# A two-layer sequence kernel: label values in a tile of their own, MLP weights split by quarters, and a new hand-written order at both ends

## The chip, the cores and the metric

The kernel runs as one program on one core of one Trainium2 chip. The metric is the device time of one execution in microseconds. The engines work side by side, each in the order of its own instruction list, and meet only at semaphores: TensorE (PE), VectorE (DVE), ScalarE (ACT), GpSimd (POOL) and SyncE (SP), which issues most of the DMAs.

## What is computed

Eight batches of 256 tokens with 256 features go through two layers. The first is an attention over 20 keys in two directions with 16 heads, the second a state-space layer (S5) and an MLP, both with modulation from a condition. Cut to its core:

```python
# layer 1, for each batch
self_feat = concat([v, q_exp]) @ W_self.T + b_self      # q_exp is 0 where a row of v sums to 0
for d in range(2):
    aff = (self_feat @ Wq[d].T + bq[d]) . (kv @ Wk[d].T + bk[d]) / 4   # 16 heads, 20 keys
    w = softmax(where(cond > 0, aff, NEG) + label_bias)
    output += (w @ kv) @ Wout[d] + bout[d]
y = v + relu(self_feat + output)
# layer 2, for each batch
u = modulate(ln(y)); xs = scan(Lam_bar, B_bar @ u)      # 256 steps in time
y2 = y + gate_a * (2 * real(C @ xs) + D * u)
out = y2 + gate_f * (gelu(modulate(ln(y2)) @ W1 + b1) @ W2 + b2)
```

## The kernel before

All large products are made in three passes, high times high, high times low and low times high part (`three`, lines 858 to 860), so each operand has a high part from ACT and a low part from DVE or POOL.

The work of a batch is in three stages: A, attention (`rowsums`, `features`, `condition_part`, `queries`, `additive`, `scores`, `own_features`, `prob_transposes`, `attend`); B, S5 (`ln_transposes(u, 0)`, `s5_in`, `scan`, `s5_out`, `gated`, `s5_transposes`, `s5_residual`, `ln_transposes(u, 1)`); C, the MLP (`mlp_up` and `mlp_down`, each in four quarters, and `mlp_transposes`). One turn interleaves A of batch `ua`, B of `ub = ua - 1` and C of `uc = ua - 2`. Before the first turn comes a written-out start with all weights, the keys and values, A(0), A(1) and B(0). Then come six turns, a seventh with only B(7) and C(6) (`turn_bc`), and an eighth with only C(7) (`turn_c`). The order on every engine is written out by hand.

The values of the keys, projected through the output weights and with their bias added, are `vo`: 4 batches by 20 rows in each of two halves. They are spread over partitions by way of DRAM: SP stores each batch eight times over (`copies_of_values`, line 381) and loads it back in six strips (`value_rows`, line 375), into `vo_rows`. POOL masks one batch of it into `vbd` (`value_blocks`, line 496) for `attend`. `vo` is no tile of its own: it lies in `ln`, which `normalize` writes. The first batch is stored and loaded alone, the other seven together:

```python
vo = ln[0:GR, :].rearrange("p n t f -> p n (t f)")
...
for b in range(1, B):
    copies_of_values(b)
load_xT(2)
sp.wait_ge(vo_stored, 16 * B)
value_rows(1, B, vo_rest)
...
def normalize(u, n):
    v = (y, y2)[n]
    if u == 0 and n == 0:
        dve.wait_ge(vo_stored, 16 * B)
    dve.wait_ge(rstd_s[n], u + 1)
```

The MLP weights are split whole: `high_part` on ACT (line 781), `low_part` of `w1` on DVE (line 1417) and of `w2` on POOL (line 614). ACT needs another table for Exp than for Gelu; a switch is an ACT_TABLE_LOAD.

## Time and profile before

| | us |
|---|---|
| median of 3 runs | 281.63 (281.59 to 282.11) |
| the profiled execution, its own time | 282.09 |
| its span, first to last instruction | 280.2 |
| PE busy | 246.9 (88%) |
| DVE, ACT, POOL busy | 200.8, 167.3, 103.3 |
| mean granted clock of PE | 0.967 |

The span is what the trace covers; 1.9 us of the profiled time lie outside it. "Busy" is the sum over an engine's instructions. The granted clock is the share of full speed that PE was given: 1.00 is 2.4 GHz and 0.50 is 1.2 GHz, and a value in between is a stretch with some of each.

### The profile page before, as it was taken

The numbers are of one execution on the slowest core, as the hardware profiler recorded it, in microseconds if no ns is written. First come the engines' busy times: TensorE is split into PE (matmuls) and PEld (weight loads), VectorE is DVE, ScalarE is ACT, GpSimd is POOL, SyncE is SP. The second block draws the span as 40 slices with busy tenths as digits, with TensorE's granted clock in tenths as the row PEclk, the third lists the DMA queues.
The fourth block names the chain that finished last, engine by engine and source line by source line (L and its number), as shares of the span: only waits on it lengthen the run. The fifth ranks groups of instructions, "written<-read, shape, count | busy, mean of one in ns | idle before, by whom it ended". The sixth has DMA issues, their size and how long they took to land.

```text
span 280.2 us, 5073 instructions
## 1 busy us (share of the span) xinstructions
PE 246.9 (88%) x1854; PEld 233.4 (83%) x1854; DVE 200.8 (72%) x427; ACT 167.3 (60%) x308; POOL 103.3 (37%) x175
## 2 busy tenths in 40 slices
PE   0889989364899999999999999999999999698894
PEld 0686979354789899999999999999899999697694
DVE  0568787579488958895989598958895798647430
ACT  2039454330488775877686678667865875472481
POOL 5745850623541264126313631463056305210100
PEclk9999997975999999999999999999999999979999
DMA  5995297493130006000500150015002000010001
GB/s 141 390 429 190 41 304 251 144 262 121 40 105 3 2 1 182 4 2 16 167 3 0 40 144 5 0 37 147 3 0 55 23 0 2 1 40 0 7 31 40
DMA packets 21403, 23.64 MB, mean 84 GB/s; under 512 B 12082, under 2 KB 16691, under 8 KB 20995
## 3 DMA queue, kind: packets, MB, share of 16 engines
q1 hardware_dynamic: 20416, 22.34, 25.9%
q10 hardware_dynamic: 962, 0.98, 1.2%
q8 instruction: 15, 0.25, 0.4%
q14 instruction: 10, 0.07, 0.1%
HBM read 18.30 MB, written 4.72 MB: 82 GB/s over the span
## 4 chain that ended last, share of the span: by engine, by line
PE 62%; DVE 19%; DMA 7%; SPq 6%; ACT 3%; issue 3%; ACTq 0%; POOL 0%; DVEq 0%
PE ps L858 13%; PE ps L859 11%; PE ps L860 11%; PE ps L982 6%; DMA vo<-ln 5%; PE ps L995 3%; PE ps L953 3%; PE ps L1004 2%; DMA stage<-in_wselfq 2%; SPq L368 2%; DVE bu L1320 2%; DVE bu L1330 2%; SPq L381 2%; DVE soft L1277 2%; DVE z L1325 2%
## 5 line engine op out<-in xcount | busy, mean ns | idle before, releaser
L501 POOL TENSOR_TENSOR soft<-soft,srec 128x640 f32<-128x640 f32 x16 | 20.4, 1278 | 67.2 <-DVE srec L1285 67.1
L858 PE MATMUL ps<-m_h,w_h 128*128 128x256 f32 x128 | 38.6, 302 | 2.7 <-DVE m_l L1352 2.7
L858 PE MATMUL ps<-gl_h,w_h 128*128 128x256 f32 x128 | 37.4, 292 | 1.8 <-DVE soft L1277 1.1
L860 PE MATMUL ps<-m_h,w_l 128*128 128x256 f32 x128 | 36.3, 283 | 0.0
L859 PE MATMUL ps<-m_l,w_h 128*128 128x256 f32 x128 | 36.2, 283 | 0.0
L860 PE MATMUL ps<-gl_h,w_l 128*128 128x256 f32 x128 | 36.2, 283 | 0.0
L859 PE MATMUL ps<-gl_l,w_h 128*128 128x256 f32 x128 | 36.2, 282 | 0.0
L720 ACT ACTIVATE late<-ps,small 128x256 f32<-128x256 f32 x64 | 26.7, 471 | 12.9 <-PE ps L860 12.9
L858 PEld LDWEIGHTS ps<-gl_h,w_h 128*128 128x128 f32 x128 | 24.4, 191 | 4.3 <-DVE soft L1277 3.1
L858 PEld LDWEIGHTS ps<-m_h,w_h 128*128 128x128 f32 x128 | 24.6, 192 | 3.3 <-issue 3.1
L1357 DVE TENSOR_TENSOR gl_l<-late,gl_h 128x512 fp32r<-128x512 f32 x32 | 21.4, 686 | 7.0 <-ACT gl_h L723 7.0
L859 PEld LDWEIGHTS ps<-m_l,w_h 128*128 128x128 f32 x128 | 24.6, 192 | 0.2
L860 PEld LDWEIGHTS ps<-m_h,w_l 128*128 128x128 f32 x128 | 24.6, 192 | 0.0
L859 PEld LDWEIGHTS ps<-gl_l,w_h 128*128 128x128 f32 x128 | 24.5, 191 | 0.0
L860 PEld LDWEIGHTS ps<-gl_h,w_l 128*128 128x128 f32 x128 | 24.4, 191 | 0.0
L687 ACT ACTIVATE pT<-ps 128x640 f32<-128x640 f32 x16 | 11.3, 704 | 21.4 <-PE ps L953 21.4
L940 PE MATMUL ps<-kbd,qT 128*128 128x160 f32 x128 | 23.4, 309 | 0.0
L982 PE MATMUL ps<-vbd,pT 128*128 128x112 f32 (+1 forms) x160 | 21.9, 288 | 1.2 <-ACT pT L687 1.2
L982 PEld LDWEIGHTS ps<-vbd,pT 128*128 128x128 f32 x160 | 20.6, 204 | 1.6 <-ACT pT L687 1.0
L723 ACT ACTIVATE gl_h<-late 128x512 fp32r<-128x512 f32 x32 | 20.2, 632 | 1.0
L940 PEld LDWEIGHTS ps<-kbd,qT 128*128 128x128 f32 x128 | 20.5, 198 | 0.0
L536 POOL TENSOR_TENSOR gdu<-uT,cur_a 128x512 f32<-128x512 f32 x8 | 9.1, 1138 | 28.9 <-ACT uT L695 28.9
(205 smaller groups left out, 703.8 us busy)
## 6 DMA issues: line engine op xcount, KB each, us to landing
adj<-in_adj SPq DMA_DIRECT2D x8, 440.0 KB, 3.4
vo<-ln SPq DMA_DIRECT2D x8, 320.0 KB
xT<-in_xT SPq DMA_DIRECT2D x8, 256.0 KB, 3.6
late<-in_wmod SPq DMA_DIRECT2D x1, 2048.0 KB, 11.1
x<-in_x SPq DMA_DIRECT2D x8, 256.0 KB, 4.0
stage<-in_w SPq DMA_DIRECT2D x2, 1024.0 KB, 6.4
out<-res SPq DMA_DIRECT2D x8, 256.0 KB, 3.7
vo_rows<-vo SPq DMA_DIRECT2D x4, 392.0 KB, 5.2
```

The lines of the kernel that those rows point to most:

```text
L501: pool.tensor_tensor(soft[:, t], soft[:, t], srec[:, t].unsqueeze(2).broadcast_to([P, D * H, M]), ALU.mult).then_inc(probs_ready, 1)
L536: pool.tensor_tensor(gdu[:], uT[:], cur_a[:, 6:6 + KT].unsqueeze(2).broadcast_to([P, KT, N]), ALU.mult)\
L687: act.activation(pT[:, t], ps[:, PROB:PROB + 2].rearrange("p b n -> p (b n)")[:, 0:NC * P], ACT.Copy)\
L720: act.activation(gl[:, k], bank((PROB, B7)[q % 2], 2, N)[:, k % 2], ACT.Gelu_apprx_tanh, bias=b12[:, k:k + 1]).then_inc(gelu_s, 1)
L723: act.activation(gl_h[:, 2 * q:2 * q + 2], gl[:, 2 * q:2 * q + 2], ACT.Copy).then_inc(gl_hs, 1)
L858: pe.matmul(out, wh, xh, start=first, stop=False, skip_group_check=True)
L859: pe.matmul(out, wh, xl, start=False, stop=False, skip_group_check=True)
L860: return pe.matmul(out, wl, xh, start=False, stop=last, skip_group_check=True)
L940: last = pe.matmul(out[:, k * HB * M:(k + 1) * HB * M], qT[:, d, k, rows_t], kbd[:, u % 2, d, k].rearrange("p h m -> p (h m)"), start=Fals ...
L953: last = pe.transpose(ps[:, PROB + c // 4, c % 4 * P:(c % 4 + 1) * P], soft[:, t].rearrange("p h m -> p (h m)")[:, c * P:(c + 1) * P], ident)
L982: last = pe.matmul(out, pT[:, t, c * P:(c + 1) * P], values, start=False, stop=t == NT - 1 and c == NC - 1, skip_group_check=True)
L1357: dve.tensor_tensor(gl_l[:, two], gl[:, two], f32(gl_h[:, two]), ALU.subtract).then_inc(gl_ls, 1)
```

## The change

1. `vo` becomes a tile of its own (`label_values`), and `normalize` no longer waits for the stores. `vo_rows` shrinks from eight batches to two, and each batch is stored and loaded by itself, in the turn ahead of its use.
2. `w1` and `w2` are still loaded whole, but split into high and low parts by quarters, and `mlp_up` and `mlp_down` of batch 0 wait for their own quarter.
3. The order inside a turn is changed on every engine.
4. The start, the first turn (2, 1, 0) and the last turn (7, 6, 5) with what follows are written out one by one; `turn_bc` and `turn_c` go, and B(7) is woven into the end of C(5) and into C(6).
5. ACT issues its first DMAs in another order: `cri`, `lbias`, `small`, `rows`, `condT`, then `wselfq`; `bout_rows` and `bri` come later than before.

```diff
-        vo_rows = sb("vo_rows", [P, B, CHUNK_AT[NC]])
+        vo_rows = sb("vo_rows", [P, 2, CHUNK_AT[NC]])
-        vo = ln[0:GR, :].rearrange("p n t f -> p n (t f)")
+        vo = sb("label_values", [GR, B // GB, D * F])
...
+            def value_rows(b):
+
+                sp.wait_ge(vo_stored, 16 * (b + 1))
+                if b >= 2:
+                    sp.wait_ge(vbd_ready, b - 1)
...
             def normalize(u, n):
                 v = (y, y2)[n]
-                if u == 0 and n == 0:
-                    dve.wait_ge(vo_stored, 16 * B)
...
+            def low_quarter(name, q):
+                whole, part_h, part_l = split[name]
+                dve.wait_ge(high[name], q + 1)
+                dve.tensor_tensor(quarter(name, part_l, q), quarter(name, whole, q), f32(quarter(name, part_h, q)),
+                                  ALU.subtract).then_inc(low[name], 1)
...
@@ POOL, turn @@
-                take_mlp_params(ub)
+                label_weights(ua)
+                rstd_of(ub, 0)
                 take_s5_params(ub)
-                label_weights(ua)
-                take_gate(uc)
-                rstd_of(ub, 0)
+                x_parts(un)
+                value_blocks(ua)
                 skip_term(ub)
                 probabilities(ua, 0)
-                value_blocks(ua)
+                take_gate(uc)
                 probabilities(ua, 1)
                 rstd_of(ub, 1)
+                take_mlp_params(ub)
@@ ACT, start @@
             own_keys()
+            high_part("wq")
+            tokens_high(1)
             keys(0)
             keys(1)
+            act.dma_start(bout_rows[:], dram["bout"].broadcast_to([GR, D * F])).then_inc(s_bout, 16)
             features_high(0)
-            high_part("wq")
-            tokens_high(1)
+            turn_tables()
             label_float(0)
-            turn_tables()
@@ PE, turn @@
                 rowsums(ua)
+                mlp_up(uc, 0)
                 features(ua)
-                mlp_up(uc, 0)
                 condition_part(ua)
                 mlp_up(uc, 1)
+                ln_transposes(ub, 0)
                 queries(ua, 0)
-                ln_transposes(ub, 0)
+                s5_in(ub)
                 queries(ua, 1)
                 additive(ua)
-                s5_in(ub)
                 mlp_up(uc, 2)
                 scores(ua, 0)
-                mlp_up(uc, 3)
                 scores(ua, 1)
                 s5_out(ub)
                 mlp_down(uc, 0, ua)
+                mlp_up(uc, 3)
+                own_features(ua)
+                s5_transposes(ub)
                 mlp_down(uc, 1, ua)
+                prob_transposes(ua, 0)
                 mlp_down(uc, 2, ua)
-                s5_transposes(ub)
-                prob_transposes(ua, 0)
-                own_features(ua)
                 mlp_down(uc, 3, ua)
                 prob_transposes(ua, 1)
+                ln_transposes(ub, 1)
+                mlp_transposes(uc)
                 attend(ua, 0)
-                ln_transposes(ub, 1)
                 attend(ua, 1)
-                mlp_transposes(uc)
@@ PE, from the end of the last turn @@
+            attend(7, 1)
+            ln_transposes(6, 1)
+            mlp_down(5, 2, 7)
+            mlp_down(5, 3, 7)
+            ln_transposes(7, 0)
+            mlp_transposes(5)
+            s5_in(7)
+            mlp_up(6, 0)
+            mlp_up(6, 1)
+            mlp_up(6, 2)
+            s5_out(7)
+            mlp_up(6, 3)
+            s5_transposes(7)
+            mlp_down(6, 0, None)
+            mlp_down(6, 1, None)
+            ln_transposes(7, 1)
+            mlp_down(6, 2, None)
+            mlp_down(6, 3, None)
+            mlp_transposes(6)
```

The first place is the start. On SP, before, these rows stand from the loads of `w1` and `w2` on; the seven stores come in a row, and the strips of seven batches after them.

```order
L392 DMA stage<-in_w1 128x2048
L392 DMA stage<-in_w2 128x2048
L381 DMA vo<-ln 20x8x512 x7
L351 DMA xT<-in_xT 128x512
L375 DMA vo_rows<-vo 128x7x112 x2
```

The same place on SP in the change:

```order
L393 DMA stage<-in_w1 128x2048
L393 DMA stage<-in_w2 128x2048
L382 DMA vo<-label_values 20x8x512
L348 DMA xT<-in_xT 128x512
L375 DMA vo_rows<-vo 128x112
```

One store and its strips stand where seven stood, and the other six batches follow later. On DVE, in the start of the change, the input weights of S5 (`bt`, `bw`) now stand ahead of the first `shift` (`smax`, `soft`) of batch 0:

```order
L1552 TENSOR_TENSOR label_values<-ps,bout_rows 80x512 x2
L1374 TENSOR_SCALAR masked<-count 128x80
L1376 TENSOR_REDUCE vbias<-weighed 128x80
L1379 SCALAR_TENSOR_TENSOR addv<-vbias,lbias,masked 128x80
L1384 CAST addn<-addv 128x4x20
L1386 TENSOR_TENSOR addn<-addv,addn 128x4x20
L1358 TENSOR_SCALAR nz<-ps,const 64x256
L1605 TENSOR_SCALAR bt<-bri,sc 128x256
L1606 TENSOR_SCALAR bt<-bri,sc 128x256
L1607 TENSOR_TENSOR bw<-bt 128x256
L1394 TENSOR_REDUCE smax<-ps 128x32
L1396 TENSOR_TENSOR soft<-ps,smax 128x640
```

Before, the same three stood behind both shifts, both sums and `features_low(1)`:

```order
L1285 RECIPROCAL srec<-ssum 128x32
L1244 TENSOR_TENSOR sf_l<-ps,sf_h 128x512
L1506 TENSOR_SCALAR bt<-bri,sc 128x256
L1507 TENSOR_SCALAR bt<-bri,sc 128x256
L1508 TENSOR_TENSOR bw<-bt 128x256
```

The second place is the border of two turns on POOL, before: behind the second `rstd` come `x_parts` (`x_l`), the two parameter copies and then `label_weights` (`weighed`).

```order
L509 TENSOR_TENSOR rstd<-veps,half 128x2
L470 TENSOR_TENSOR x_l<-xT,x_h 128x512
L524 COPY cur_f<-par_f 128x4
L516 COPY cur_a<-par_a 128x8
L477 TENSOR_TENSOR weighed<-weighed,lbias 128x880
```

The same border in the change:

```order
L511 TENSOR_TENSOR rstd<-veps,half 128x2
L526 COPY cur_f<-par_f 128x4
L480 TENSOR_TENSOR weighed<-weighed,lbias 128x880
L509 TENSOR_TENSOR veps<-mv,eps 128x2
L511 TENSOR_TENSOR rstd<-veps,half 128x2
L518 COPY cur_a<-par_a 128x8
L473 TENSOR_TENSOR x_l<-xT,x_h 128x512
```

`weighed` now follows almost at once behind the `rstd` for which `normalize(ub, 1)` on DVE waits. The third place is the end, on DVE, before, from `residual(7)` (`y`) on: the normalized rows (`ln`) of batch 7 come behind `mlp_low(6)` (`m_l`) and `result(5)` (`res`).

```order
L1291 SCALAR_TENSOR_TENSOR y<-ps,x 128x512
L1298 BN_STATS st<-y 128x6 x2
L1304 BN_AGGR mv<-st 128x2 x2
L1352 TENSOR_TENSOR m_l<-mt,m_h 128x256 x2
L1362 TENSOR_TENSOR res<-ps,y2_kept 128x512
L1312 TENSOR_SCALAR ln<-y,mv,rstd 128x256 x2
L1357 TENSOR_TENSOR gl_l<-late,gl_h 128x512
L1318 TENSOR_TENSOR bu<-ps,rot 128x256
```

In the change:

```order
L1410 SCALAR_TENSOR_TENSOR y<-ps,x 128x512
L1417 BN_STATS st<-y 128x6 x2
L1423 BN_AGGR mv<-st 128x2 x2
L1429 TENSOR_SCALAR ln<-y,mv,rstd 128x256 x2
L1479 TENSOR_TENSOR res<-ps,y_kept 128x512
L1469 TENSOR_TENSOR m_l<-mt,m_h 128x256 x2
L1435 TENSOR_TENSOR bu<-ps,rot 128x256
L1437 TENSOR_TENSOR bu<-ps,turn_sin 64x256 x2
```

`normalize(7, 0)` now stands directly behind its statistics, and the scan's first step (`bu`) directly behind `m_l`. On PE, `attend(7)` has moved ahead of the last two quarters of `mlp_down(5)`, as the diff shows.

## Rows read from the trace of the kernel before

**Rows 1.** The page: busy time, share of the span and instructions of each engine.

```profile
PE 246.9 (88%) x1854; PEld 233.4 (83%) x1854; DVE 200.8 (72%) x427; ACT 167.3 (60%) x308; POOL 103.3 (37%) x175
```

**Rows 2.** Who PE waited for: us in total, times, longest.

```profile
PE ps L1012 <- DVE late L1333: 5.4, 2, 5.2
PE ps L995 <- DVE ln L1312: 4.4, 2, 3.9
PE ps L858 <- DVE m_l L1352: 2.7, 2, 2.2
```

**Rows 3.** Stretches: length, busy PE, PEld, DVE, ACT, POOL, then PE's clock, DMA share, GB/s.

```profile
57.00:76.00 19.00, 12.56 (x65) 11.22 (x66) 13.08 (x28) 5.13 (x8) 6.85 (x7) 0.73 0.59 138
131.92:159.36 27.44, 27.11 (x221) 26.31 (x220) 22.29 (x49) 19.87 (x38) 10.39 (x13) 1.00 0.16 48
241.26:264.00 22.74, 18.14 (x123) 16.20 (x121) 14.38 (x34) 10.90 (x23) 3.43 (x9) 0.92 0.04 12
```

**Rows 4.** PE by stretch around the end: length, busy, clock, DMA share, GB/s.

```profile
244.80:248.00 3.20, 3.20 (x17) 0.50 0.24 82
```

**Rows 5.** Chain that ended last, 35 to 60 us: start, length, what.

```profile
41.39 12.75 DMA vo<-ln
54.17 2.70 DVE ln L1312
```

**Rows 6.** POOL in order of time: start, length, line, operation.

```profile
23.73 1.92 POOL L477 TENSOR_TENSOR weighed<-weighed,lbias 128x880 f32<-128x880 f32 x1 [5.35 <-ACT weighed L657]
...
33.14 1.92 POOL L477 TENSOR_TENSOR weighed<-weighed,lbias 128x880 f32<-128x880 f32 x1
...
52.21 4.50 POOL L614 TENSOR_TENSOR w_l<-stage,w_h 128x2048 fp32r<-128x2048 f32 x1
...
236.34 1.28 POOL L501 TENSOR_TENSOR soft<-soft,srec 128x640 f32<-128x640 f32 x1
```

**Rows 7.** DVE in order of time.

```profile
24.67 1.04 DVE L1255 TENSOR_SCALAR masked<-count 128x80 f32<-128x80 f32 x1
...
32.59 0.82 DVE L1275 TENSOR_REDUCE smax<-ps 128x32 f32<-128x640 f32 x1 [1.59 <-PE ps L940]
33.45 0.82 DVE L1277 TENSOR_TENSOR soft<-ps,smax 128x640 f32<-128x640 f32 x1
...
39.55 0.55 DVE L1506 TENSOR_SCALAR bt<-bri,sc 128x256 f32<-128x256 f32 x1
...
40.52 0.43 DVE L1508 TENSOR_TENSOR bw<-bt 128x256 f32<-128x256 f32 x1
...
44.11 0.20 DVE L1255 TENSOR_SCALAR masked<-count 128x80 f32<-128x80 f32 x1
...
45.89 0.24 DVE L1267 TENSOR_TENSOR addn<-addv,addn 128x80 fp32r<-128x80 f32 x1
...
47.23 0.69 DVE L1291 SCALAR_TENSOR_TENSOR y<-ps,x 128x512 f32<-128x512 f32 x1 [1.09 <-PE ps L982]
...
62.30 0.41 DVE L1318 TENSOR_TENSOR bu<-ps,rot 128x256 f32<-128x256 f32 x1
...
66.20 0.42 DVE L1333 TENSOR_TENSOR late<-bu 128x256 f32<-128x256 f32 x1
...
259.80 0.73 DVE L1312 TENSOR_SCALAR ln<-late,mv,rstd 128x256 f32<-128x256 f32 x2 [1.08 <-POOL rstd L509]
```

**Rows 8.** PE in order of time.

```profile
24.30 0.39 PE L858 MATMUL ps<-sf_h,wq_h 128*128 128x256 f32 x1
...
75.50 0.60 PE L995 MATMUL ps<-const,ln 128*128 128x128 f32 x4
...
78.68 0.36 PE L858 MATMUL ps<-m_h,w_h 128*128 128x256 f32 x1 [0.56 <-DVE m_l L1352]
```

**Rows 9.** ACT in order of time.

```profile
229.70 1.28 ACT L683 ACT_TABLE_LOAD   x1
230.99 0.74 ACT L683 ACTIVATE soft<-soft 128x640 f32<-128x640 f32 x1
```

More of the change, by code:

```diff
@@ L440, in _ @@
             key_blocks(B - 1)
+            copies_of_values(B - 1)
+            value_rows(B - 1)
             load_x(B - 1)
@@ L781, in high_part, with high_quarter @@
                 act.activation(part_h[:], whole[:], ACT.Copy).then_inc(high[name], 1)
+            def high_quarter(name, q):
+                whole, part_h, _ = split[name]
+                act.wait_ge(loaded[name], 16)
+                act.activation(quarter(name, part_h, q), quarter(name, whole, q), ACT.Copy).then_inc(high[name], 1)
             def own_keys():
@@ new lines, in _ @@
+            high_quarter("w2", 3)
+            features_full(2)
+            s5_input(1)
+            tokens_high(3)
+            gelus(0, 0)
+            queries(2, 0)
+            queries(2, 1)
+            additive(2)
+            gelus(0, 1)
+            exponentials(2, 0)
+            gelus(0, 2)
+            exponentials(2, 1)
+            gelus(0, 3)
+            transposed(2, 0)
+            mlp_output(0)
+            transposed(2, 1)
+            mlp_input(1)
+            label_float(3)
@@ new lines, in _ @@
+            all_turns(turn)
+            gelus(5, 0)
+            features_high(7)
+            s5_input(6)
+            features_full(7)
+            gelus(5, 1)
+            queries(7, 0)
+            queries(7, 1)
+            load_gelu_table(6)
+            additive(7)
+            gelus(5, 2)
+            keep_y2(5)
+            exponentials(7, 0)
+            exponentials(7, 1)
+            gelus(5, 3)
+            transposed(7, 0)
+            transposed(7, 1)
+            mlp_input(6)
+            mlp_output(5)
@@ new lines, in _ @@
+            condition_part(2)
+            additive(2)
+            mlp_up(0, 0)
+            ln_transposes(1, 0)
+            queries(2, 0)
+            s5_in(1)
+            queries(2, 1)
+            mlp_up(0, 1)
+            scores(2, 0)
+            mlp_up(0, 2)
+            s5_out(1)
+            scores(2, 1)
+            mlp_up(0, 3)
+            s5_transposes(1)
+            mlp_down(0, 0, 2)
+            own_features(2)
+            mlp_down(0, 1, 2)
+            prob_transposes(2, 0)
@@ new lines, in _ @@
+            mlp_down(0, 2, 2)
+            mlp_down(0, 3, 2)
+            prob_transposes(2, 1)
+            ln_transposes(1, 1)
+            attend(2, 0)
+            attend(2, 1)
+            mlp_transposes(0)
+            all_turns(turn)
+            rowsums(7)
+            mlp_up(5, 0)
+            features(7)
+            condition_part(7)
+            ln_transposes(6, 0)
+            mlp_up(5, 1)
+            s5_in(6)
+            queries(7, 0)
+            queries(7, 1)
+            additive(7)
@@ new lines, in _ @@
+            mlp_up(5, 2)
+            scores(7, 0)
+            scores(7, 1)
+            mlp_up(5, 3)
+            s5_out(6)
+            mlp_down(5, 0, 7)
+            own_features(7)
+            s5_transposes(6)
+            prob_transposes(7, 0)
+            mlp_down(5, 1, 7)
+            prob_transposes(7, 1)
+            attend(7, 0)
+            attend(7, 1)
[4 more added lines that the diff above has]
+            mlp_transposes(5)
@@ L1234, in _ @@
+            mlp_down(7, 1, None)
+            mlp_down(7, 2, None)
+            mlp_down(7, 3, None)
+            mlp_transposes(7)
         @block.vector
```

392 lines of the change are left out of this document (224 added, 168 removed).

## Prediction, made before the change was run

> **What bounds the kernel now.** I read the page first: PE is busy for 246.9 of 280.2 us and no other engine comes near it [rows 1]. So the question is where PE is not at work, or works slowly, and the stretches of the trace answer it [rows 3]. A steady turn takes 27.44 us and PE is busy for 27.11 of them at full clock: there PE is the bound, and no order of the same work can give more than about 0.3 us a turn. The two ends are another matter. From 57 to 76 us PE is busy for 12.56 of 19.00 at a mean clock of 0.73; from 241.26 to 264.00 for 18.14 of 22.74 at 0.92. Who PE waited for names the same places: 5.4 us for the scan's output (`late`, line 1333), 4.4 for `ln` and 2.7 for `m_l` [rows 2]. The chain of waits says why the wait for `ln` is there: 12.75 us of the stores of `vo` out of `ln`'s own bytes, and then a `normalize` instruction that takes 2.70 [rows 5], where two of them take 0.73 elsewhere [rows 7]. The view of POOL shows what that second part is: the low part of `w2` ran from 52.21 to 56.71, and the first of the two `normalize` instructions ended with it [rows 6].
>
> **What the change takes out and puts in.** All times are on the clock of the profiled execution; I walk the new order with the durations of the old one.
>
> The very start gets later. `tokens_high(1)` now stands ahead of the copies of the keys and waits for the features of batch 0, and `features_low(0)` stands behind the signed sines, so behind a table load of 1.28 [rows 9]. My walk has `features_high(0)` end near 22.8, the sines near 24.8, and three DVE instructions of at most 0.69 behind them: `queries(0, 0)` begins at 26.5, not 24.30 [rows 8]. `wselfq`, for which PE's first matmul waits, has `cri` and `small` ahead of it now; the walk has 0.7 us for that, a guess between nothing and 1.5, and most of it hides behind the steps just named.
>
> The first `shift` gets later still. POOL's run from `weighed(0)` to the end of the input scales took 33.14 - 23.73 = 9.4 us [rows 6]. It now begins behind the sines and `label_float(0)`, near 25.8, and ends at 35.2. `s5_weights` waits for it on DVE and now stands ahead of `shift(0, 0)`; it takes 40.95 - 39.55 = 1.4 [rows 7]. So `shift(0, 0)` begins at 36.6 instead of 32.59: 4.0 us lost. That is the price of this step, and nothing covers it, since `sums`, POOL's probabilities and `attend(0)` all queue behind.
>
> From there to `residual(0)` it was 47.23 - 32.59 = 14.6 us [rows 7]. Quarters of `w1_h` and `w1_l` replace whole ones in that stretch, and the queries of batch 1 fill PE between the transposes. I walk 13.1 (14.6 if the quarters bring nothing), which puts `residual(0)` at 49.7. Its end, statistics and the way by POOL (0.69, about 1.0, and 1.08 as DVE waited for `rstd` at 258.7 [rows 7]) give 52.5; `shift(1, 0)` stands ahead, and `normalize(0, 0)` runs from 53.4 to 54.1. There are no stores to wait for, and `w2` is not being split at that moment. The transposes that began at 57.00 begin at 54.2: 2.8 us gained, net of the 4.0 lost.
>
> From those transposes to `ln_transposes(0, 1)` it was 75.50 - 57.00 = 18.5 us [rows 7, 8]. New: 2.8 for `sums(1, 0)` and `shift(1, 1)`, the scan 66.62 - 62.30 = 4.3 [rows 7], 5.4 for `s5_out`, `gated`, transposes, residual, statistics; then `label_biases(2)`, 46.13 - 44.11 = 2.0, which is new here and hides the 1.08 of `rstd`; then 0.73. That is 15.2. Out of the chain are `scores(1, 1)` ahead of `s5_in`, and `own_features` and `prob_transposes` between `s5_out` and `s5_transposes`. `ln_transposes(0, 1)` comes at 69.4, and the first `mlp_up` the same 3.2 behind it as before (75.50 to 78.68 [rows 8]): 72.6. A quarter of the low part of `w2` (4.50 / 4 = 1.1 [rows 6]) may stand in DVE's way at `m_l`; I add 0.8 and take 73.4 against 78.68. **Gain of the start: 5.3 us**, between 2.5 (PE at half clock through the chain, `residual(0)` at 51.2) and 6.5.
>
> The rest of the first turn: the same work. Two more table loads (2 x 1.28 [rows 9]) fall on ACT, which is busy for 19.87 of 27.44 [rows 3], and my walk finds PE ahead of none of them. 0. The page "ScalarE: Activation LUTs" of the Trainium skill, section "What ACT_TABLE_LOAD costs", puts a switch at about 2.66 us, with a drain of 1.38 behind the load. By it the two would be 5.3 us instead of 2.6, the third and fourth quarter of `mlp_down` would wait for their Gelu, and the forecast would be some 1.4 us higher, an estimate: 273.7. The trace shows no such drain: the Exp began 0.01 us behind the load's end [rows 9].
>
> The four steady turns: I laid the new order out with the old durations and came to 27.2 to 27.7 us, against 27.44. New small waits appear (`s5_transposes` for `gated`, 0.25) and old ones go. 0, with -1 to +1.5 in all. The new DMAs, seven batches of six strips in place of one batch and one of seven, run in turns in which the DMA share is 0.16 [rows 3]; SP has time for them. 0.
>
> The end: from 241.26 to 264.00 PE did B(7) and C(6) in 22.74 us, busy for 18.14 [rows 3]; 3.20 of these were at 0.50 clock [rows 4], so the work is 18.14 - 1.6 = 16.5 us at full clock. In the new order S5 of batch 7 begins under `mlp_down(5)`, its scan (4.3) lies under three quarters of `mlp_up(6)`, and its statistics under `mlp_down(6)`. Waits that stay: `m_l(6)` behind `result(5)`, 0.9; `ln_transposes(7, 1)` for POOL's `rstd`, 0.7; `ff_copied`, 0.2. 18.3 us. **Gain of the end: 4.4**, less 0.4 for a wait in the last turn itself, where `attend(7)` has less cover: 4.0. Bounds: 6.2 (no wait at all) and 2.0 (half the old waits stay, and the clock falls again).
>
> The sum: 282.09 - 5.3 - 4.0 = 272.8 for a profiled execution. The median of the runs shown is 0.46 below the profiled one, so 272.3.
>
> **The rivals.**
>
> Only the end pays. If the late `shift(0, 0)` is not made good, because `value_rows(1)` lands behind the loads of `w1` and `w2` and POOL's `value_blocks(1)` now stands ahead of the `rstd` of `normalize(0, 0)`, that step comes near 57 as before. For it: SP issues that row of DMAs only near 45 to 48 us. Against: `attend(0)` ends no sooner than that anyway. Time: 281.6 - 4.0 = 277.6, or 276.5 if a third of the chain's 3.3 (18.5 - 15.2) is kept.
>
> The steady turns get denser. The waits of 0.3 a turn go, and the ends reach their good bounds: 281.6 - 6.5 - 5.5 - 1.2 = 268.4. Against: my walk finds waits of its own.
>
> DVE and POOL shut each other out, and the change ends slower. The rows: `masked` at 24.67 took 1.04, where the same took 0.20 at 44.11, and ended 0.06 behind POOL's `weighed` [rows 6, 7]; the `normalize` of 2.70 ended with `w2`'s low part in the same way [rows 5, 6]. New in each turn: `weighed` (1.92 [rows 6]), by my walk, starts 0.15 us behind the `rstd` for which `normalize(ub, 1)` waits. If POOL gets in between the two `normalize` instructions, `ln_transposes(ub, 1)`, `mlp_transposes` and `attend`, which stand behind it on PE, come up to 1.9 later. A second place is `gelu_low(uc, 2)`, which now meets `probabilities(ua, 1)` (1.28 [rows 6]): together up to 3.2 a turn, five times, 16 us: 281.6 - 9.3 + 16 = 288. It decides from 9.3 / 5 = 1.9 a turn on. At the first place alone, in half its size: 281.6 - 9.3 + 5 = 277. Against: DVE is there first by 0.1 us in both. In "SBUF — State Buffer" the Trainium skill says that the port pair of the two is an exclusive lock for the whole instruction, also for a DVE instruction with two SBUF inputs. The trace agrees for the one-input instructions above; for two inputs, the second place, no row before shows DVE waiting.
>
> **How the numbers follow.** Both ends pay: 0.52, 269 to 275.5. Only the end: 0.17, 276 to 278. Denser: 0.12, 267 to 269. The lock at one place: 0.12, 275 to 280. The lock at both, slower: 0.04. Nothing, gains and new waits in balance: 0.03. The range of 268 to 278 leaves out the slower case, the balance, and parts of the lock and of the dense case, about 0.18. Within 0.2% is what a measurement of this kernel can tell from no change. Faster 0.94, same 0.02, slower 0.04.
>
> **What the new profile would show.** `shift(0, 0)` near 36.6, `normalize(0, 0)` near 53.4 in 0.8 us, no wait for a store of `vo`, the first `mlp_up` near 73.4, five turns of 27.2 to 27.7, and 18 us where there were 22.7. I am wrong if a steady turn is over 28.5 (look at the length of `normalize` and of `gelu_low`), if POOL waits long for `vo_rows` in the start, or if the clock falls at the end.

## The result, and the profile after

The changed kernel takes 278.67 us (median of 4 runs, 276.88 to 279.12) against 281.61 for the kernel before: a ratio of 0.9874, 95% interval 0.9844 to 0.9904. It is 1.3% faster where 3.3% was forecast, and 0.7 us above the range. The profiled execution, the longest of the four, took 279.12 us with a span of 277.3; before, 282.09 and 280.2.

The page's busy line and PE's waits of the changed kernel, which answer to [rows 1, 2]:

```profile
PE 246.3 (89%) x1854; PEld 231.7 (84%) x1854; DVE 210.4 (76%) x430; ACT 173.8 (63%) x317; POOL 103.7 (37%) x178
```

```profile
PE ps L1178 <- DMA stage<-in_wselfq: 9.7, 1, 9.7
PE ps L1063 <- DVE ln L1429: 6.1, 8, 0.9
PE ps L1080 <- DVE late L1450: 3.9, 1, 3.9
...
PE ps L924 <- DVE m_l L1469: 0.9, 2, 0.6
```

PE is busy as before. The waits for `late` and `m_l` are shorter, but that for `ln` has grown from 4.4 us in 2 places to 6.1 in 8, and DVE is busy for 9.6 us more with three instructions more: some of its instructions take longer. The starts of the row sums (line 941) of the first steady turn and of turn (7, 6, 5), and three stretches of the changed kernel (the last steady turn, B(7) with C(6), and C(7)), give the places (columns as in [rows 3]):

```profile
103.92 0.36 PE L941 MATMUL ps<-x_h,ones_r 128*128 128x256 f32 x1
...
216.09 0.36 PE L941 MATMUL ps<-x_h,ones_r 128*128 128x256 f32 x1
```

```profile
188.27:216.32 28.05, 27.11 (x221) 26.21 (x220) 24.07 (x48) 20.18 (x37) 10.36 (x13) 1.00 0.19 44
...
243.90:261.50 17.60, 15.66 (x118) 14.38 (x118) 12.82 (x27) 9.84 (x21) 2.78 (x6) 1.00 0.05 16
261.50:277.30 15.80, 12.31 (x101) 11.63 (x99) 4.15 (x6) 7.20 (x15) 0.00 (x0) 0.97 0.10 35
```

Before, the same two row sums began at 104.26 and 213.98. So start and first turn together gained 0.34 us where 5.3 was forecast; the four steady turns take 28.04 us each (216.09 - 103.92 = 112.17, by 4) instead of 27.43 and lose 2.45, where 0 was forecast; and from 216.09 to the end it is 61.2 instead of 66.2 us, 5.0 gained where 4.0 was forecast. 0.34 - 2.45 + 5.0 = 2.9, the difference of the spans. The stretch B(7), C(6) is 17.60 us at full clock instead of 22.74 at 0.92 [rows 3].

What a steady turn has lost to is seen in the last of them, first on POOL, then DVE, then PE:

```profile
181.96 0.69 POOL L511 TENSOR_TENSOR rstd<-veps,half 128x2 f32<-128x2 f32 x1
182.59 0.19 POOL L526 COPY cur_f<-par_f 128x4 f32<-128x4 f32 x1
182.74 1.92 POOL L480 TENSOR_TENSOR weighed<-weighed,lbias 128x880 f32<-128x880 f32 x1
```

```profile
182.68 2.44 DVE L1429 TENSOR_SCALAR ln<-late,mv,rstd 128x256 f32<-128x256 f32 x2
184.72 0.40 DVE L1429 TENSOR_SCALAR ln<-late,mv,rstd 128x256 f32<-128x256 f32 x1
```

```profile
184.85 0.33 PE L1063 MATMUL ps<-const,ln 128*128 128x128 f32 x1 [0.93 <-DVE ln L1429]
```

`normalize(ub, 1)` is two instructions; the first DVE row shows both together, the second row the second of them alone. They take 0.73 us elsewhere and end here 0.46 us behind POOL's `weighed`, and PE waits for them: the rival of the prediction, at its first place. At its second place DVE came through in the steady turns, and POOL took longer (1.59 us instead of 1.28):

```profile
178.84 0.63 DVE L1474 TENSOR_TENSOR gl_l<-late,gl_h 128x512 fp32r<-128x512 f32 x1
```

```profile
179.01 1.59 POOL L503 TENSOR_TENSOR soft<-soft,srec 128x640 f32<-128x640 f32 x1 [0.41 <-DVE srec L1404]
```

The kernel before also had a long product right behind that `rstd`, `x_l`. It did no harm, since POOL had to wait for ACT's high part first, and `normalize` (183.71 to 184.44) was done by then:

```profile
185.05 1.29 POOL L470 TENSOR_TENSOR x_l<-xT,x_h 128x512 fp32r<-128x512 f32 x1 [1.38 <-ACT x_h L651]
```

In the start, DVE in order of time:

```profile
35.48 0.82 DVE L1394 TENSOR_REDUCE smax<-ps 128x32 f32<-128x640 f32 x1 [0.43 <-PE ps L1008]
...
51.62 0.69 DVE L1410 SCALAR_TENSOR_TENSOR y<-ps,x 128x512 f32<-128x512 f32 x1 [1.16 <-PE ps L1050]
...
55.62 0.73 DVE L1429 TENSOR_SCALAR ln<-y,mv,rstd 128x256 f32<-128x256 f32 x2
...
64.05 1.44 DVE L1450 TENSOR_TENSOR late<-bu 128x256 f32<-128x256 f32 x1
...
73.39 1.73 DVE L1429 TENSOR_SCALAR ln<-late,mv,rstd 128x256 f32<-128x256 f32 x2
```

and PE and POOL:

```profile
9.70 2.05 PE L1178 MATMUL ps<-stage,condT 128*128 128x256 f32 x4 [9.70 <-DMA stage<-in_wselfq]
...
56.18 0.67 PE L1063 MATMUL ps<-const,ln 128*128 128x128 f32 x4 [0.81 <-DVE ln L1429]
...
65.63 2.04 PE L1080 MATMUL ps<-late,cw 128*128 128x256 f32 x4 [3.85 <-DVE late L1450]
...
73.86 0.45 PE L1063 MATMUL ps<-const,ln 128*128 128x128 f32 x2 [0.17 <-DVE ln L1429]
75.18 0.44 PE L1063 MATMUL ps<-const,ln 128*128 128x128 f32 x2 [0.88 <-DVE ln L1429]
...
78.19 0.36 PE L924 MATMUL ps<-m_h,w_h 128*128 128x256 f32 x1 [0.28 <-DVE m_l L1469]
```

```profile
39.25 1.20 POOL L498 TENSOR_TENSOR vbd<-vo_rows,const 128x576 f32<-128x576 f32 x1 [5.43 <-DMA vo_rows<-vo]
...
63.94 1.26 POOL L603 TENSOR_TENSOR w_l<-stage,w_h 128x512 fp32r<-128x512 f32 x1 [3.68 <-ACT w_h L789]
...
73.77 1.20 POOL L498 TENSOR_TENSOR vbd<-vo_rows,const 128x576 f32<-128x576 f32 x1 [1.17 <-PE ps L1050]
```

The wait for the stores of `vo` is gone and `normalize(0, 0)` takes 0.73 us. But `late` takes 1.44 beside a quarter of `w2` (0.42 in [rows 7]), `normalize(0, 1)` 1.73 beside `vbd`, and `s5_out` 2.04 at a clock of 0.50, so that the first `mlp_up` comes at 78.19, half a microsecond before the old 78.68 [rows 8].

### The profile page after: what moved, and what is told of

It is laid out like the page before. It is cut to its first block, busy times and chain, and to the rows that moved or that the text cites. A ratio compares the mean times of both kernels' runs of the same rounds, so it can differ in the third digit from the quotient of the medians.

```text
span 277.3 us, 5140 instructions
## 1 busy us (share of the span) xinstructions
PE 246.3 (89%) x1854; PEld 231.7 (84%) x1854; DVE 210.4 (76%) x430; ACT 173.8 (63%) x317; POOL 103.7 (37%) x178
## 4 chain that ended last, share of the span: by engine, by line
PE 47%; DVE 31%; ACT 6%; issue 4%; SPq 3%; DMA 3%; POOL 3%; ACTq 1%; POOLq 0%; DVEq 0%
PE ps L924 8%; PE ps L926 8%; PE ps L925 8%; PE ps L1050 6%; DVE ln L1429 4%; PE ps L1063 3%; DVE gl_l L1474 3%; DVE soft L1396 3%; DVE smax L1394 3%; PE ps L1072 3%; DMA stage<-in_wselfq 2%; SPq L365 2%; DVE ssum L1402 2%; DVE bu L1437 2%; DVE bu L1447 2%
## 5 line engine op out<-in xcount | busy, mean ns | idle before, releaser
L924 PE MATMUL ps<-gl_h,w_h 128*128 128x256 f32 x128 | 38.0, 297 | 1.0 <-DVE gl_l L1474 1.0
L924 PE MATMUL ps<-m_h,w_h 128*128 128x256 f32 x128 | 37.0, 289 | 0.9 <-DVE m_l L1469 0.9
L503 POOL TENSOR_TENSOR soft<-soft,srec 128x640 f32<-128x640 f32 x16 | 21.6, 1353 | 25.5 <-DVE srec L1404 25.5
L1474 DVE TENSOR_TENSOR gl_l<-late,gl_h 128x512 fp32r<-128x512 f32 x32 | 22.1, 697 | 5.5 <-ACT gl_h L744 5.5
L473 POOL TENSOR_TENSOR x_l<-xT,x_h 128x512 fp32r<-128x512 f32 x6 | 8.2, 1364 | 41.6 <-ACT x_h L672 41.6
L1008 PE MATMUL ps<-kbd,qT 128*128 128x160 f32 x128 | 22.2, 299 | 0.0
L924 PE MATMUL ps<-sf_h,wq_h 128*128 128x256 f32 x64 | 20.3, 317 | 0.6 <-DVE sf_l L1363 0.6
L1050 PE MATMUL ps<-vbd,pT 128*128 128x112 f32 (+1 forms) x160 | 19.7, 279 | 0.0
L480 POOL TENSOR_TENSOR weighed<-weighed,lbias 128x880 f32<-128x880 f32 x8 | 15.3, 1915 | 11.4 <-ACT weighed L678 11.4
L1008 PEld LDWEIGHTS ps<-kbd,qT 128*128 128x128 f32 x128 | 19.5, 190 | 0.0
```

The lines of the kernel that those rows point to most:

```text
L480: pool.tensor_tensor(weighed[:], weighed[:], wbias[:].unsqueeze(1).broadcast_to([P, NT * D * M, L]), ALU.mult).then_inc(label_weighed, 1)
L503: pool.tensor_tensor(soft[:, t], soft[:, t], srec[:, t].unsqueeze(2).broadcast_to([P, D * H, M]), ALU.mult).then_inc(probs_ready, 1)
L924: pe.matmul(out, wh, xh, start=first, stop=False, skip_group_check=True)
L1008: last = pe.matmul(out[:, k * HB * M:(k + 1) * HB * M], qT[:, d, k, rows_t], kbd[:, u % 2, d, k].rearrange("p h m -> p (h m)"), start=Fals ...
L1050: last = pe.matmul(out, pT[:, t, c * P:(c + 1) * P], values, start=False, stop=t == NT - 1 and c == NC - 1, skip_group_check=True)
L1474: dve.tensor_tensor(gl_l[:, two], gl[:, two], f32(gl_h[:, two]), ALU.subtract).then_inc(gl_ls, 1)
```

## The experiments

Ratios are to the kernel before, on the same chip; "by the ratios" means the difference to the 0.9874 of the changed kernel times 281.6 us, good to about 1 us. "First `mlp_up`" and turns (the mean of the four steady ones, for e1 of the first three) are of the profiled execution. That is one execution of each kernel, and the runs of one kernel lie up to 4 us apart: the one shown of the changed kernel is its longest, that of e3 its shortest. So a difference between two traces can be larger than what the ratios give, and where both stand below, the ratio is the measure of the gain.

| run | median us | ratio (95%) | first `mlp_up` | steady turn |
|---|---|---|---|---|
| before | 281.6 | 1 | 78.68 | 27.43 |
| changed | 278.67 | 0.9874 (0.9844 to 0.9904) | 78.19 | 28.04 |
| e1 | 273.56 | 0.9722 (0.9680 to 0.9764) | 76.21 | 26.78 |
| e2 | 276.38 | 0.9823 (0.9784 to 0.9863) | 76.75 | 28.06 |
| e3 | 275.06 | 0.9783 (0.9743 to 0.9823) | 72.22 | 28.05 |
| e4 | 278.09 | 0.9881 (0.9838 to 0.9925) | 78.53 | 28.05 |
| e5 | 282.40 | 1.0033 (1.0011 to 1.0055) | 78.56 | 27.43 |
| e6 | 281.35 | 0.9984 (0.9961 to 1.0008) | 79.24 | 27.43 |
| e7 | 276.26 | 0.9817 (0.9790 to 0.9844) | 75.37 | 28.05 |
| e8 | 270.33 | 0.9604 (0.9575 to 0.9632) | 72.81 | 26.78 |
| e9 | 295.60 | 1.0524 (1.0477 to 1.0570) | 79.23 | 29.5 to 31.4 |
| e10 | 279.98 | 0.9939 (0.9915 to 0.9964) | 77.67 | 27.44 |
| e11 | 275.81 | 0.9812 (0.9781 to 0.9842) | 72.55 | 27.44 |
| e12 | 270.62 | 0.9625 (0.9596 to 0.9653) | 73.09 | 26.78 |
| e13 | 276.06 | 0.9811 (0.9785 to 0.9837) | 76.13 | 28.06 |
| e14 | 269.27 | 0.9555 (0.9535 to 0.9575) | 73.70 | 26.78 |
| e15 | 279.57 | 0.9919 (0.9891 to 0.9948) | 78.38 | 28.04 |
| e16 | 272.03 | 0.9649 (0.9624 to 0.9673) | 74.88 | 26.78 |

**The steady turns: e1 and e9.**

```diff
 def turn(un, ua, ub, uc):            # POOL, e1
+    take_mlp_params(ub)
     label_weights(ua)
...
     rstd_of(ub, 1)
-    take_mlp_params(ub)
```

> The changed kernel with one edit: on POOL the modulation of the MLP (take_mlp_params) stands at the head of a steady turn again, ahead of label_weights, so that label_weights no longer runs right behind the reciprocal root that releases normalize(ub,1). Lock theory: DVE's two tensor_scalar of normalize take 0.73 us each time instead of 2.13, TensorE's eight waits for ln (6.1 us in all) go to under 1.5 us, the four steady turns fall from 28.04 to 27.1 to 27.5 us each, and the kernel is 2.0 to 3.6 us faster than the changed one (275 to 276.7). Rival, the order on TensorE (three products between s5_out and mlp_down moved, the transposes of ln ahead of mlp_transposes) is what costs the 0.61 us a turn: the lock's 1.4 us goes from DVE's row but a turn stays at 27.9 or more and the time at 278 or more.

Better than the lock theory's best number: three turns of 26.78 us, and DVE and the stretch of such a turn read

```profile
178.21 0.73 DVE L1429 TENSOR_SCALAR ln<-late,mv,rstd 128x256 f32<-128x256 f32 x2
```

```profile
155.53:182.31 26.78, 26.78 (x222) 26.23 (x220) 22.36 (x49) 20.09 (x37) 10.67 (x14) 1.00 0.28 72
```

PE is busy for the whole turn. In the fourth turn, behind which the written-out end still begins with `label_weights(7)`, `ln` took 2.31 us and the turn 27.91. So one lock costs a turn 1.1 to 1.3 us, and the new order without it is 0.65 us denser than the old one. In e1 `take_mlp_params` waits 3.90 us for ACT's `mt`, and so `weighed`, behind it, begins at 182.47 instead, well after `normalize` is done.

By the ratios e1 gains 4.3 us on the changed kernel, 3.8 of them (3 x 1.26) in these turns. In its trace the first `mlp_up` is 2.0 us earlier too, though nothing in the start was edited. `late` began 0.14 us ahead of the quarter of `w2` there, took its usual time, and POOL had to wait:

```profile
63.63 0.43 DVE L1450 TENSOR_TENSOR late<-bu 128x256 f32<-128x256 f32 x1
```

```profile
63.77 1.41 POOL L603 TENSOR_TENSOR w_l<-stage,w_h 128x512 fp32r<-128x512 f32 x1 [2.98 <-ACT w_h L789]
```

e9 puts the same neighbourhood into the kernel before (only the first turn keeps `label_weights` at its head):

```diff
-    label_weights(ua)                # POOL, head of the turn
...
     rstd_of(ub, 1)
+    label_weights(un)
     x_parts(un)
```

> The kernel before with one edit: on POOL label_weights of the next batch stands right behind rstd_of(ub,1), where the changed kernel has it, and no longer at the head of the next turn; all else as before. Lock theory (a POOL product over 880 elements keeps DVE's tensor_scalar waiting while it runs): normalize(ub,1) takes 1.7 to 2.4 us instead of 0.73 in the five turns, TensorE, which reads ln 0.6 us behind DVE there, waits about 1 us more in each, the steady turns go from 27.43 to 28.1 to 28.7 us and the kernel is 3 to 6 us slower than before. Rival, the 2.13 us of the changed kernel come from its other work at that place (DVE's own queue, the tile of the values): normalize stays at 0.73 and the time within 0.5 us of before.

The sign and the mechanism are those of the lock theory, the size is three times what it gave: 14.8 us by the ratio. POOL, DVE and PE at 192 us:

```profile
192.10 1.92 POOL L477 TENSOR_TENSOR weighed<-weighed,lbias 128x880 f32<-128x880 f32 x1
193.97 1.33 POOL L470 TENSOR_TENSOR x_l<-xT,x_h 128x512 fp32r<-128x512 f32 x1
```

```profile
192.17 3.28 DVE L1314 TENSOR_SCALAR ln<-late,mv,rstd 128x256 f32<-128x256 f32 x2 [1.15 <-POOL rstd L509]
```

```profile
194.22 0.44 PE L997 MATMUL ps<-const,ln 128*128 128x128 f32 x2 [0.94 <-DVE ln L1314]
195.51 0.69 PE L997 MATMUL ps<-const,ln 128*128 128x128 f32 x2 [0.85 <-DVE ln L1314]
195.99 2.31 PE L984 MATMUL ps<-vbd,pT 128*128 128x112 f32 x10
```

The first half of `ln` waits for `weighed` and the second, since POOL has the next product ready, for `x_l` too. PE then waits twice, and the ten products of `attend` behind that take 2.31 us where they took 1.27 in the same kernel, 4 us earlier: the clock is 0.86 in the 11.8 us around them.

**The wait for the copies, alone and with the lock: e5, e10, e11.** e5 is the first part of the change in the kernel before (the tile of its own, both waits for the copies gone, batches copied one by one); e10 leaves out `low_part("w2")`; e11 does both. The last two compute something else than the reference and serve only for the times.

> The kernel before with the first part of the change alone: the label values in a tile of their own, normalize(0,0) and mlp_up(0,0) no longer waiting for the copies, and the rows of the values loaded batch by batch; every list of work as before. Predicted mechanism: normalize(0,0) no longer waits for the stored copies (2.70 us of the chain), so the first mlp_up starts 1.0 to 2.5 us earlier than 78.68 and the kernel is 1.0 to 2.5 us faster than before; the low part of w2 on POOL (4.50 us from 52.21) now meets normalize and may take 1 us of it. Rival: the wait only moves to the low parts and to attend(1,0), whose rows of values are loaded later, and the time is within 0.5 us of before.

> The kernel before without POOL's low part of w2 (4.50 us from 52.21): it is left out, and TensorE takes the high part of w2 a second time in its place, so the output is not the reference's; the wait for the copies of the values stays. In the kernel before, normalize(0,0) starts at 54.17 after that wait and takes 3.01 us, until 57.1, just when the low part of w2 is done (56.7). If the low part is what holds it, it takes 0.73 us here and the first mlp_up starts 1.5 to 2.3 us earlier than 78.68. Rival, the 3.01 us belong to the wait for the copies: nothing moves by more than 0.3 us.

> The kernel before with the values in a tile of their own and copied batch by batch, and without POOL's low part of w2 (TensorE takes the high part twice, so the output is not the reference's). With the low part this edit moved normalize(0,0) from 54.17 to 51.44 but its end only from 57.1 to 56.5. If wait and lock cover each other, this kernel has both gone: normalize(0,0) ends at 52.2 to 52.9, 4 us earlier than before, and the first mlp_up starts 2.5 to 4.0 us earlier than 78.68, more than the two edits give apart. Rival, what is behind it (scores(1,1), the softmax of unit 1) sets the scan's start, and the first mlp_up moves by 1 to 2 us only.

`normalize(0, 0)` in e5, e10 and e11, one row from each:

```profile
51.44 5.04 DVE L1314 TENSOR_SCALAR ln<-y,mv,rstd 128x256 f32<-128x256 f32 x2 [1.08 <-POOL rstd L514]
```

```profile
55.78 0.73 DVE L1310 TENSOR_SCALAR ln<-y,mv,rstd 128x256 f32<-128x256 f32 x2 [4.88 <-DMA vo<-ln]
```

```profile
51.64 0.73 DVE L1312 TENSOR_SCALAR ln<-y,mv,rstd 128x256 f32<-128x256 f32 x2 [1.09 <-POOL rstd L514]
```

POOL in e5 at that moment:

```profile
51.35 0.19 POOL L521 COPY cur_a<-par_a 128x8 f32<-128x8 f32 x1
51.50 4.50 POOL L619 TENSOR_TENSOR w_l<-stage,w_h 128x2048 fp32r<-128x2048 f32 x1
```

With the wait gone the two instructions begin 2.7 us earlier and last 2.0 longer: POOL's low part, until 56.00, holds them until it is done. The first `mlp_up` moves by 0.1 us, and the time does not fall, against both the mechanism (1.0 to 2.5 us faster) and, by a little, the rival. It even rises by 0.9 us by the ratio (0.7 between the medians): 0.3 in the span (280.2 us in the median of its runs, 279.9 before) and 0.4 outside it (2.3 us instead of 1.9); for the latter the trace gives no reason. Without the low part alone the first `mlp_up` comes 1.0 us earlier, 1.7 by the ratio. That is less than expected, and the stores landed 1.6 us later in this execution, so that `normalize` began at 55.78 instead of 54.17. Without both it is 6.1, more than the 2.5 to 4.0 expected, and 5.3 by the ratio: each of the two hid the other.

**The end alone: e6.** The last three turns of before in the new order, the rest as before.

> The kernel before with the written-out end alone (the last three turns of TensorE, VectorE, ScalarE and POOL in the order of the changed kernel; start, steady turns, values and weights as before). If the changed kernel's end gains what its trace shows from its last row sums on (61.0 us instead of 66.0), this one is 4 to 5.5 us faster than before (276.2 to 277.7). Rival: half of that gain came from entering the end with the new steady order, and it is 1 to 3 us.

0.2%, no more than can be told from nothing: below both. In its trace the way from the last row sums to the end took 65.0 us instead of 66.2, so 1.2 of the 5.0. The new end is not worth 5 us by itself. It begins with `mlp_up(5, 0)` right behind the row sums, and the old steady turn delivers `m_l` too late for that:

```profile
217.95 0.36 PE L904 MATMUL ps<-m_h,w_h 128*128 128x256 f32 x1 [2.72 <-DVE m_l L1448]
```

In the changed kernel `mlp_low` stands ahead of `residual` on DVE, and there is no such wait.

**The start: e2, e3, e4, e7, e13, e15.**

```diff
     probabilities(1, 0)              # POOL, e2
-    low_quarter("w2", 0)
     probabilities(1, 1)
     label_weights(2)
+    low_quarter("w2", 0)
     rstd_of(0, 1)
-    value_blocks(2)
...
     skip_term(1)
+    value_blocks(2)
```

> The changed kernel with one edit: in POOL's start the first low quarter of w2 stands behind label_weights(2), not between probabilities(1,0) and (1,1), and value_blocks(2) stands behind skip_term(1), so that neither runs while DVE computes the scan's gate product of unit 0 or normalize(0,1). Lock theory: the DVE product that took 1.44 us falls to about 0.42, normalize(0,1) from 1.73 to 0.73, the first mlp_up starts 1.5 to 2.0 us earlier than 78.19, and the kernel is 1.5 to 2.0 us faster. Rival, the chain from ln_transposes(0,0) to ln_transposes(0,1) is long because of TensorE's half clock and its own order: the two DVE rows shorten, the first mlp_up moves by under 0.5 us.

`late` took 0.43, `normalize(0, 1)` 0.73, and the first `mlp_up` came 1.4 us earlier, though this execution began 0.3 later; 1.4 by the ratios. That is the lock theory, a little below its range. For `normalize(0, 1)` the edit is the cause: it took 1.73 in every kernel that kept `value_blocks(2)` there. For `late` it is not shown, since it took 0.43 in e1 without the edit too.

e7 keeps PE at work instead (`nz` is the label mask, `B7` a bank that is free then):

```diff
+def fill(n):                         # PE, e7: 7, 10 and 28 of them
+    for i in range(n):
+        pe.matmul(bank(B7, N), ones_r[:], nz[:], start=True, stop=True)
```

> The changed kernel with 45 products more on TensorE whose result nobody reads (ones by the label mask, 256 columns, into a bank that is free then): 7 ahead of ln_transposes(0,0), 10 ahead of s5_in(0), 28 ahead of s5_out(0), where TensorE waits 0.81, 1.21 and 3.85 us now. If the granted clock of 0.50 from 58 to 60.2 and from 65.6 to 70 us comes from these idle stretches, s5_in(0) and s5_out(0) take 1.0 to 1.2 us each instead of 2.04, s5_transposes(0) 0.6 instead of 1.12, and the first mlp_up starts 1.5 to 2.4 us earlier than 78.19. Rival: the clock stays at 0.50 there, or what comes behind waits for DVE and POOL anyway, and the first mlp_up stands at 77.9 or later.

The granted clock from 66 to 68 us, in the changed kernel and in e7:

```profile
66.00:68.00 2.00, 2.00 (x7) 1.53 (x7) 0.85 (x3) 0.00 (x0) 1.32 (x2) 0.50 0.00 0
```

```profile
66.00:68.00 2.00, 1.84 (x17) 1.84 (x18) 1.97 (x4) 0.29 (x1) 1.85 (x1) 1.00 0.03 8
```

The first `mlp_up` came 2.8 us earlier, more than the theory's 2.4: `s5_in(0)` took 1.10 us instead of 2.04, so that `late` began 0.15 us ahead of the quarter of `w2` and took 0.43. By the ratios it is 1.6 us. The six runs lie within 1.1 us, the four of the changed kernel within 2.2.

> The changed kernel with two edits: the first low quarter of w2 behind label_weights(2) and value_blocks(2) behind skip_term(1) on POOL, as in the run that moved them alone; and on TensorE 6, 9 and 22 products that nobody reads ahead of ln_transposes(0,0), s5_in(0) and s5_out(0). If lock and half clock are all that the predicted walk left out, the chain from ln_transposes(0,0) to ln_transposes(0,1) takes 15.0 to 15.6 us instead of 17.7 (to the first half) or 19.0 (to the second), and the kernel is at 273.5 to 275.5. Rival, the order has a wait of its own there: the chain stays at 16.2 or more, the kernel at 275.5 to 276.5, hardly better than either edit alone.

The chain from `ln_transposes(0, 0)` (56.90) to `ln_transposes(0, 1)` (72.09) took 15.2 us, which is what the prediction had walked. So lock and half clock together are what that walk left out. But the time is the rival's: the clock fell to 0.58 from 72 to 74 us, behind the last of the fill, and the next products took back what the chain had given.

> The changed kernel with one edit: on ACT's queue condT and wselfq are issued ahead of c_ri, lbias, small and rows. If the start is set by the first product on TensorE (9.70 now, 8.30 in the kernel before, both waiting for wselfq), it moves back to 8.1 to 8.5 and the kernel gains 0.8 to 1.4 us. Rival: what ends the start's waits is POOL (its scales, then value_blocks(0)), so that the first product moves by 1.4 us and the first mlp_up by less than 0.3 us.

The first row of PE shows how far off "8.1 to 8.5" was:

```profile
4.38 2.05 PE L1178 MATMUL ps<-stage,condT 128*128 128x256 f32 x4 [4.38 <-DMA stage<-in_wselfq]
```

The first product came 5.3 us earlier, `ln_transposes(0, 0)` 3.2 and the first `mlp_up` 6.0 (here too `late` was 0.14 us ahead of the quarter and took 0.42); 2.6 by the ratios, more than the theory.

> The changed kernel with one edit: in POOL's start value_blocks(0) stands behind probabilities(0,1), and label_weights(1) at the head, so that POOL does not stand still 5.43 us for the rows of the values ahead of the probabilities. Theory that this wait holds up the start: prob_transposes(0,0) starts 1.4 to 2.4 us earlier than 43.70, residual(0) on DVE starts up to 1.5 us earlier than 51.62, and the kernel gains 0.7 to 1.5 us. Rival: attend(0,0) then waits for value_blocks(0) instead, residual(0) starts where it did, and the time is within 0.3 us of the changed kernel.

The time is the rival's, by another wait: `prob_transposes(0, 0)` came at 43.00, but PE then waited 0.87 us for `sf` of batch 1, which on ACT stood behind a quarter of the weights that waited for its load, and `residual(0)` came at 52.03.

> The changed kernel with one edit: queries(1,0) and queries(1,1) stand behind attend(0,1) on TensorE and behind transposed(0,1) on ScalarE, as in the kernel before, and no longer between the transposes of batch 0's probabilities and attend(0). Theory that these 24 products (44.19 to 46.78 and 47.70 to 49.20, 4.1 us) are what holds residual(0): it starts 2 to 3.5 us earlier than 51.62. As the queries then come ahead of scores(1,0), the first mlp_up moves by less: 0.5 to 2.0 us earlier than 78.19, 276.5 to 278. Rival, the second transposes of the probabilities or ScalarE's copies hold attend(0,1) until 49 us anyway: residual(0) within 0.7 us of 51.62 and the time within 0.5 us of the changed kernel, or above it since scores(1,0) is later.

The time is the rival's, and 1.3 us worse by the ratios. `residual(0)` came only 0.9 us earlier, as `attend(0)` now ran at half clock (0.50 from 46 to 50), and DVE's `shift(1, 0)`, which stands ahead of `normalize(0, 0)`, waited for the scores of batch 1:

```profile
56.68 0.82 DVE L1394 TENSOR_REDUCE smax<-ps 128x32 f32<-128x640 f32 x1 [4.16 <-PE ps L1008]
```

`ln_transposes(0, 0)` went from 56.18 to 58.83. So the queries of batch 1 are better left where the change has them.

**Put together: e8, e12, e14, e16.** e8 is e1 (with `take_mlp_params(6)` ahead of `label_weights(7)` as well), e2 and e3; e12 adds the fill, e14 to e8 an earlier load of `const`; e16 adds e15's edit to e14.

```diff
     load("wself")                    # SP, e14
+    sp.dma_start(const[:, 0:C_LATE], ...)
     load("xkv")
     load_xT(0)
-    sp.dma_start(const[:, 0:C_LATE], ...)
```

> The changed kernel with three edits together: take_mlp_params ahead of label_weights on POOL in each steady turn and in the last written-out turn that has label_weights(7); the first low quarter of w2 and value_blocks(2) moved out of the way of DVE in the start; condT and wselfq issued first on ACT's queue. Alone they took the kernel from 278.67 to 273.56, 276.38 and 275.06. If each takes away a wait of its own, the gains add up to 11.0 us and the time is 267 to 269.5. Rival: the first two orders of the start share one path, so that about 1.5 us of it are lost, 269.5 to 271.

> The combined kernel (270.33 us) with products on TensorE that nobody reads in three of its waits at the start: 6 ahead of ln_transposes(0,0), 9 ahead of s5_in(0), 19 ahead of s5_out(0), where it waits 0.81, 1.21 and 2.60 us. In that kernel only the stretch 60 to 70 us is below 1.00 there (0.83), so a constant clock is worth less than the 2.4 us that it gave in the changed kernel: 0.3 to 1.5 us, 268.8 to 270.0. Rival: the added products get in the way of the real ones, and it is equal or slower.

> The combined kernel (270.33 us) with one edit: on SP's queue the first part of const is issued ahead of xkv and the features of batch 0, since TensorE waits 3.23 us for it behind its first products. If that wait sets the start, the products go on 1 to 3 us earlier and the time is 268 to 269.5. Rival, xkv and the features are needed right behind it and land later by as much: within 0.4 us of 270.33.

> The kernel of the last run but one (combined, const first, 269.27 us) with the same edit: queries(1,0) and (1,1) behind attend(0,1). By the theory residual(0) starts 2 us earlier and the time is 267.8 to 269.0; by the rival it is within 0.5 us of 269.27 or above.

e8 came out at 270.33, in the range of its rival: the steady turns at 26.78, and 7.6 us by the ratios where the three edits gave 4.3, 1.4 and 2.6. Filling gave nothing more (e12, a miss). e14 gave another 1.1 us between the medians, 1.4 by the ratios, within its theory's range, but its interval touches e8's. In its profiled execution, its longest, PE's wait for `const` is 1.10 us instead of 3.23 and the products behind it begin 2.1 us earlier (7.48 instead of 9.63), yet `queries(0, 0)` comes 1.4 us later than in e8; what carries the gain to the end is not shown. e16 cost 2.6 by the ratios. e14 is the best kernel: 269.27 us, 4.5% faster than before, with steady turns in which PE has no idle time:

```profile
152.98:179.75 26.77, 26.77 (x222) 26.24 (x220) 22.36 (x49) 20.12 (x37) 10.69 (x14) 1.00 0.28 73
```

## Why the prediction was off

**The end** (4.0, bounds 2.0 to 6.2): right in mechanism and about in size. The stretch B(7), C(6) was walked at 18.3 us and took 17.60, the end gained 5.0. What the prediction did not say, and e6 shows, is that most of this gain needs the new steady turn ahead of it.

**The steady turns** (0, -1 to +1.5 in all): the step that failed. Two parts of opposite sign were in it. The order itself is denser by 0.65 us a turn, a rival with 0.12 that thought of 0.3; and `weighed` right behind `rstd` locks `normalize(ub, 1)` for 1.26 us in each of four turns, a rival with 0.12 too, "277". It was set aside with "DVE is there first by 0.1 us in both". At the first place DVE's row begins 0.06 us ahead of POOL's, and it lost all the same; at the second, `gelu_low(uc, 2)`, it begins 0.17 ahead, and it won (0.63 us) in the steady turns. Only in the first turn did POOL's row come first there, and `gl_l` took 1.38 and PE waited 0.96 for it. So the walk had the order of the starts right and took too small a lead for enough. The sign that it gave, a steady turn over 28.5 us, did not come up, because the denser order hid half of the lock: 27.43 - 0.65 + 1.26 = 28.04. The move is undone in e1 and made in another kernel in e9, so its cause is shown. By the parts of the profiled executions, the miss of 278.67 - 272.3 = 6.4 us is 4 x 1.26 = 5.0 for the lock and 5.0 for start and first turn, less 4 x 0.65 = 2.6 for the denser order and 1.0 for the end.

**The start** (5.3, bounds 2.5 to 6.5): the other step that failed; it gave 0.5. Point by point: `queries(0, 0)` was walked at 26.5 and came at 26.65; `shift(0, 0)` 36.6 and 35.48; `residual(0)` 49.7 and 51.62; `ln_transposes(0, 0)` 54.2 and 56.18; the chain to the second half of `ln_transposes(0, 1)` 15.2 and 19.0. The last term, 3.8 us, is lock and half clock, as e2, e7 and e13 show; the prediction named both and priced them at 0.8 and as a bound. 1.0 of it is `normalize(0, 1)` beside `vbd`. The other 2.8 hang together: at the clock of 0.50 `s5_in(0)` took 2.04 us, `late` began later by that, and so the quarter of `w2` was there first. In e1 and e3, with the same lists at this place, `s5_in(0)` took 1.10, `late` 0.43 and 0.42, and the chain 16.5 and 16.2: this part of the term is not the same in every execution.

The term ahead of it, 13.1 us from `shift` to `residual`, took 16.1, even more than the old 14.6. Here the path was wrong. The chain of waits that ended last does not pass through `shift(0, 0)`. It goes by SP, which issues the key blocks until 34.2 and then the strips of batch 0 until 36.7; they land at 39.1, and POOL, which has stood still for them for 5.43 us, has `vbd` and `weighed` ahead of the probabilities. In e4, where `vbd` stands behind the probabilities, `shift(0, 0)` began 1.6 us later (37.12) and `residual(0)` only 0.4 later. But e4 gained nothing, since ACT's `sf` of batch 1 was late as well, and no run takes both waits away. What this part would give is open; a granted clock of 0.78 from 46 to 50 us is in it too.

**The first loads** (0.7, mostly hidden): the walk's 0.7 was measured at 1.4 (8.30 before, 9.70 now). It is not what the walk missed, since `queries(0, 0)` came within 0.15 us of it. But "most of it hides" does not hold for this start: 3.2 of the 5.3 us that e3 gains at the first product still stand at `ln_transposes(0, 0)`.

**The wait for the copies**: the prediction read the old `normalize` of 2.70 us as POOL's lock and said that `w2` would not be split at that moment. e5, e10 and e11 bear this out: taking the wait away alone brings nothing, and what the new tile can gain needs the low part out of the way, as the change has it.

**Table loads** (0): the first turn, from the first `mlp_up` to the next row sums, took 25.73 us instead of 25.58 with the added loads in it.

## What to carry to other kernels

Before an order is laid out with old durations, look at what stands beside each DVE instruction on POOL: a long POOL product ready at the same moment as the DVE instruction for which TensorE waits costs up to its own length. Behind an instruction that has to wait for something later it cost nothing: `x_l` behind ACT's high part before, `weighed` behind `take_mlp_params` in e1. A lead of 0.06 us in a walk is no lead. Two stalls that cover each other must be priced together; removing one shows nothing (e5), removing both shows more than the sum (e11). A new end, start or turn is tried with its neighbours: what it asks for at its first instruction is set by the list ahead of it (e6).
